# Bias rows in two one-pass parts, a reordered end of the first attention, a row-sum mean for norm 2, and low-rank rows later

**Profiler page.** One profiled execution on the slowest core, in us unless ns is written; L12 is line 12 of the kernel. 1 busy time (PEld: TensorE's weight loads), 2 busy tenths in 40 slices (PEclk: granted clock), 3 DMA queues, 4 the chain that ended last, 5 costly groups with the idle time before them and its releaser, 6 DMA issues.

```text
span 157.6 us, 3075 instructions; the slowest of 8 cores (154.9 to 157.6 us)
## 1 busy us (share of the span) xinstructions
PE 150.1 (95%) x1218; PEld 122.1 (77%) x1218; DVE 115.5 (73%) x213; ACT 90.8 (58%) x169; POOL 21.9 (14%) x27
## 2 busy tenths in 40 slices
PE   7988999999999999889999999999999998999991
PEld 7966987688878888547867599996567798878991
DVE  0167889999999695997731798467489949999442
ACT  3256889886676567659510121217689998975300
POOL 8301000000000000000000270004554403500000
PEclk9999999999999999999986999999999999999999
DMA  6699999999999999999999999899981000000002
GB/s 68 178 256 330 340 300 322 342 335 320 321 317 327 326 331 333 324 343 333 326 304 347 345 328 333 314 339 325 301 194 48 0 0 4 0 0 0 0 0 71
DMA packets 8886, 36.75 MB, mean 233 GB/s; under 512 B 868, under 2 KB 2404, under 8 KB 7112
## 3 DMA queue, kind: packets, MB, share of 16 engines
q1 hardware_dynamic: 8872, 36.55, 73.1%
HBM read 36.29 MB, written 0.26 MB: 232 GB/s over the span
## 4 chain that ended last, share of the span: by engine, by line
issue 48%; PE 37%; DMA 5%; DVE 4%; SPq 2%; POOL 1%; ACT 0%; POOLq 0%
PE banks L1063 9%; PE banks L1192 5%; DMA resid<-x_dram 5%; PE banks L1169 5%; PE banks L1071 4%; PE banks L1134 4%; DVE stats L578 1%; PE banks L1116 1%; PE banks L1091 1%; PE banks L923 1%; PE banks L1182 1%; PE banks L1104 1%; PE banks L917 1%; POOL rstd L358 1%; SPq L300 1%
## 5 line engine op out<-in xcount | busy, mean ns | idle before, releaser
L923 PE MATMUL banks<-ones 128*128 128x128 f32 x110 | 16.5, 313 | 1.0 <-DVE ones L612 1.0
L923 PEld LDWEIGHTS banks<-ones 128*128 128x128 f32 x110 | 15.6, 225 | 2.2 <-issue 1.1
L358 POOL TENSOR_TENSOR rstd<-variance,power 128x1 f32<-128x1 f32 x4 | 3.3, 818 | 89.9 <-DVE variance L585 89.9
L610 DVE SCALAR_TENSOR_TENSOR rest<-rest,rest 128x1792 f32<-128x1792 f32 x7 | 14.2, 2024 | 2.1 <-DMA rest<-rest_dram 2.0
L1063 PE MATMUL banks<-xnT,wqkv 128*128 128x128 f32 x128 | 14.7, 276 | 0.0
L1063 PEld LDWEIGHTS banks<-xnT,wqkv 128*128 128x128 f32 x128 | 14.4, 192 | 0.1
L601 DVE SCALAR_TENSOR_TENSOR keys<-banks,col_biases,keys 64x512 fp32r<-64x512 f32 x16 | 12.0, 749 | 2.5 <-ACT keys L402 2.1
L402 ACT ACTIVATE keys<-banks,col_biases 64x512 fp32r<-64x512 f32 x16 | 10.9, 681 | 4.4 <-PE banks L908 4.2
L647 DVE TENSOR_REDUCE rawmax<-banks 128x1 f32<-128x512 f32 x16 | 11.0, 687 | 0.8 <-PE banks L953 0.7
L455 ACT COPY probsT<-banks 128x512 f32<-128x512 f32 x16 | 9.4, 589 | 3.0 <-PE banks L960 2.6
L416 ACT ACTIVATE probs<-banks,negmax 128x512 f32<-128x512 f32 x16 | 10.8, 674 | 0.0
(11 more groups left out here) (178 smaller groups left out, 332.5 us busy)
## 6 DMA issues: line engine op xcount, KB each, us to landing
rest<-rest_dram SPq DMA_DIRECT2D x14, 896.0 KB, 14.5
wqkv<-wqkv_dram SPq DMA_DIRECT2D x6, 1024.0 KB, 15.4
wfc_raw<-wfc_dram SPq DMA_DIRECT2D x4, 1024.0 KB, 25.2
wpj_raw<-wpj_dram SPq DMA_DIRECT2D x4, 1024.0 KB, 28.7
wout<-wout_dram SPq DMA_DIRECT2D x1, 2048.0 KB, 34.7
wq<-wq_dram SPq DMA_DIRECT2D x1, 1024.0 KB, 10.9
wo<-wo_dram SPq DMA_DIRECT2D x1, 1024.0 KB, 18.5
ctx_raw<-ctx_dram SPq DMA_DIRECT2D x3, 256.0 KB, 6.0
```

The costliest lines, as they stand in the source:

```text
L610: dve.scalar_tensor_tensor(first[:], first[:], 0.0, second[:], ALU.mult, ALU.mult, accum_out=nansum[:, at_k:at_k + 1]).then_inc(rest_seen, 1)
L923: pe.matmul(bank[:, 0:P], ones[:], ones[:], start=True, stop=True)
```

**Timings so far.**

| what | us |
|---|---|
| median of 3 runs | 157.74 (157.49 to 158.34) |
| the profiled execution's own time | 159.42 |
| its span on the slowest core (core 5) | 157.6 |
| spans of the 8 cores | 154.9 to 157.6 |
| TensorE matmuls busy | 150.1 (95%) |
| VectorE busy | 115.5 (73%) |
| ScalarE busy | 90.8 (58%) |

**Reference program.**

```python
def _layernorm(x, axis=-1, eps=1e-05):
    m = jnp.mean(x, axis=axis, keepdims=True)
    v = jnp.var(x, axis=axis, keepdims=True)
    return (x - m) / jnp.sqrt(v + eps)

# cross attention, 16 heads of 32, x (16,64,512), ctx (16,512,384)
q = query @ Wq + bq; k = key_value @ Wk + bk; v = key_value @ Wv + bv      # split into heads
attn = softmax(clip(q @ k.T * scale, -CLAMP, CLAMP))
attn = where(any(isnan(attn)), 1.0 / Nkv, attn)
xattn = (attn @ v) @ Wo + bo

# latent attention, 32 heads of 32
out = softmax(q @ k.T * scale) @ v @ w_out + b_out                          # q, k, v = x @ w_qkv
attn = (out - mu) / sqrt(var + 1e-6) * ln_gamma + ln_beta

def qat_lora_linear(x, W, b, A, B):                                         # W to 8 bits, by its largest value
    Wq = fake_quant_weight(W)
    return x @ Wq.T + b + SCALING * (x @ A.T) @ B.T                         # rank 16

x = x + xattn(_layernorm(x), ctx_768)
x = x + attn(_layernorm(x))
x = x + qat_lora_linear(gelu(qat_lora_linear(_layernorm(x), W_fc, ...)), W_proj, ...)
```

**Patch.** The four bias rows (`b_out`, `bo`, gamma, beta) are split into a high and a low part of type fp32r, on ScalarE after head 11 and on VectorE after head 12, and each row is spread by two matmuls of that type in place of one in fp32. GpSimd clears the tile before the rows are loaded. At the end of the first attention two warming matmuls go, and the NaN sum and the transpose of outputs 2 come ahead of the weighted values of head 14. In norm 2 the sum of each row comes with the addition of the residual, its mean is taken off, and the variance is summed from the centred rows afterwards; before, both came from the statistics instructions. The last quarter of W_fc is rounded before norm 2, between the statistics of the two halves stands `scales(1)`, and the transpose of `unscale` and the first `add_lora` calls stand later in TensorE's program.

```diff
+        ones_r = place("ones_r", [P, P], F32R)
+        ones = ones_r[:].bitcast(F32)
+        rows_low = keep.over("rows_low", [P, D], F32R)
+        row_sum, row_mean, square_sum = (place(n, [P, 1]) for n in ("row_sum", "row_mean", "square_sum"))
+        rows_high = cross.over("rows_high", [P, D], F32R)
...
+            sp.wait_ge(rows_zeroed, 1)
             sp.dma_start(row_biases[0:P:LR, :], a["rows"]).then_inc(rows_loaded, DMA)
...
+            pool.memset(row_biases[:], 0.0).then_inc(rows_zeroed, 1)
...
+                if n == 11:
+                    act.wait_ge(rows_loaded, DMA)
+                    act.copy(rows_high[:], row_biases[:]).then_inc(rows_are_high, 1)
...
+                if n == 12:
+                    dve.wait_ge(rows_are_high, 1)
+                    low(rows_low[:], row_biases[:], rows_high[:], rows_are_low)
...
-            scales(1)
-
-            for half in range(2):
+            fc_last_whole()
+
+            def latent_statistics(half):
                 dve.wait_ge(y2_ready, half + 1)
                 half_statistics(y2_banks[half][:, 0:D // 2], half)
+
+            latent_statistics(0)
+            scales(1)
+            latent_statistics(1)
             moments_of_halves(2)
...
-            dve.scalar_tensor_tensor(resid[:], y_rows[:], rstd[:], resid[:], ALU.mult, ALU.add).then_inc(x_ready, 1)
+            dve.scalar_tensor_tensor(resid[:], y_rows[:], rstd[:], resid[:], ALU.mult, ALU.add, accum_out=row_sum[:]).then_inc(x_ready, 1)
             dve.wait_ge(x_ready, 3)
-
-            for half in range(2):
-                half_statistics(resid[:, half * D // 2:(half + 1) * D // 2], half)
-            moments_of_halves(3)
+            dve.tensor_scalar(row_mean[:], row_sum[:], 1.0 / D, None, ALU.mult).then_inc(mean2_ready, 1)
+            dve.wait_ge(mean2_ready, 1)
             for half in range(2):
                 cols = slice(half * D // 2, (half + 1) * D // 2)
-                dve.tensor_scalar(xn[:, cols], resid[:, cols], moments[:, 0:1], None, ALU.subtract).then_inc(xn_ready, 1)
-            fc_last_whole()
+                dve.tensor_scalar(xn[:, cols], resid[:, cols], row_mean[:], None, ALU.subtract).then_inc(xn_ready, 1)
+            dve.wait_ge(xn_ready, 6)
+            dve.scalar_tensor_tensor(y_rows[:], xn[:], 1.0, xn[:], ALU.mult, ALU.mult, accum_out=square_sum[:]).then_inc(squared, 1)
+            dve.wait_ge(squared, 1)
+            dve.tensor_scalar(variance[:], square_sum[:], 1.0 / D, NORM_EPS[3], ALU.mult, ALU.add).then_inc(eps_added, 1)
...
-            def add_bias(half):
-                pe.matmul(y_banks[half][:, 0:D // 2], ones[LR:LR + 1, :], bo_row[:, half * D // 2:(half + 1) * D // 2], start=True, stop=False)
-
-            keep_warm(2, S_ps[0])
+            def spread_row(i, to, cols, stop):
+
+                row = slice(LR * i, LR * i + 1)
+                for n, part in enumerate((rows_high, rows_low)):
+                    mm = pe.matmul(to, ones_r[row, :], part[row, cols], start=(n == 0), stop=(stop and n == 1))
+                return mm
+
             turn_probs(N - 1)
-            weighted_values(N - 2)
+            pe.wait_ge(nan_step, 2)
+            pe.matmul(S_ps[0][:, 0:1], ones[:], anynan[:], start=True, stop=True).then_inc(nan_summed, 1)
             pe.wait_ge(uniform_ready, 1)
             turn_outputs(2)
-            pe.wait_ge(rows_loaded, DMA)
-            add_bias(0)
-            pe.wait_ge(nan_step, 2)
-            pe.matmul(T_ps[0][:, 0:1], ones[:], anynan[:], start=True, stop=True).then_inc(nan_summed, 1)
+            weighted_values(N - 2)
+            pe.wait_ge(rows_are_low, 1)
+            spread_row(BO, y_banks[0][:, 0:D // 2], slice(0, D // 2), False)
             weighted_values(N - 1)
-            add_bias(1)
+            spread_row(BO, y_banks[1][:, 0:D // 2], slice(D // 2, D), False)
...
-            for i, row in enumerate((gamma_row, beta_row)):
-                pe.matmul(U[i][:], ones[LR * (2 + i):LR * (2 + i) + 1, :], row, start=True, stop=True).then_inc(rows_spread, 1)
+            for i, row in enumerate((GAMMA, BETA)):
+                spread_row(row, U[i][:], slice(0, D), True).then_inc(rows_spread, 1)
...
-                            pe.matmul(y2_banks[half][:, 0:D // 2], ones[0:1, :], bout_row[:, cols], start=True, stop=False)
+                            spread_row(BOUT, y2_banks[half][:, 0:D // 2], cols, False)
...
             hidden(0)
-            pe.wait_ge(unscale_ready, 1)
-            pe.transpose(T_ps[1][0:LR, 0:TOK], unscale[:], ident[:]).then_inc(unscale_turned, 1)
-
             pe.wait_ge(a_low, 2)
...
             hidden(1)
+            pe.wait_ge(unscale_ready, 1)
+            pe.transpose(T_ps[1][0:LR, 0:TOK], unscale[:], ident[:]).then_inc(unscale_turned, 1)
+            hidden(2)
             add_lora(0)
             add_lora(1)
-            hidden(2)
             add_lora(2)
             turn_hidden(0)
             hidden(3)
```

More of the change, by code:

```diff
@@ L89, in perceiver @@
         ident = place("ident", [P, P])
-        ones = place("ones", [P, P])
+        ones_r = place("ones_r", [P, P], F32R)
+        ones = ones_r[:].bitcast(F32)
         xn = place("xn", [P, D])
@@ L94, in perceiver @@
         row_biases = place("row_biases", [P, D])
-        bout_row, bo_row, gamma_row, beta_row = (row_biases[LR * i:LR * i + 1, :] for i in range(4))
+        rows_low = keep.over("rows_low", [P, D], F32R)
+        BOUT, BO, GAMMA, BETA = range(4)
         col_biases = place("col_biases", [P, 3, DC])
@@ L205, in perceiver @@
         y_ready, x_ready, beta_added, rows_spread = sem("y_ready"), sem("x_ready"), sem("beta_added"), sem("rows_spread")
+        rows_zeroed, rows_are_high, rows_are_low = (sem(n) for n in ("rows_zeroed", "rows_are_high", "rows_are_low"))
         piece_ready, piece_copied, lvals_zeroed, lvals_ready = (sem(n) for n in ("piece_ready", "piece_copied", "lvals_zeroed", "lvals_ready"))
@@ L208, in perceiver @@
         lsum_ready, lsum_inverted, lnormed, lturned, lturned_copied, lpv_ready, louts_ready = (sem(n) for n in ("lsum_ready", "lsum_inverted", "lnormed", "lturned", "lturned_copied", "lpv_ready", "louts_ready"))
-        y2_ready, y2_step = sem("y2_ready"), sem("y2_step")
+        y2_ready, y2_step, mean2_ready, squared = sem("y2_ready"), sem("y2_step"), sem("mean2_ready"), sem("squared")
         part_seen, wmax_ready, max_spread, allmax_turned, allmax_ready, scale_step = (sem(n) for n in ("part_seen", "wmax_ready", "max_spread", "allmax_turned", "allmax_ready", "scale_step"))
@@ L678, in choose @@
                 shape = (P, chunks.stop - chunks.start, batches.stop - batches.start, Q)
-                dve.copy_predicated(at[:, chunks, batches], T_ps[0][:, 0:1].bitcast(I32).unsqueeze(1).unsqueeze(2).to_broadcast(shape),
+                dve.copy_predicated(at[:, chunks, batches], S_ps[0][:, 0:1].bitcast(I32).unsqueeze(1).unsqueeze(2).to_broadcast(shape),
                                     uniform[:, chunks, batches].unsqueeze(3).to_broadcast(shape)).then_inc(at_ready, 1)
```

**After the run.** New time over old: 0.9882, so faster.

The changed kernel took 156.71 us, against 158.52 us for the kernel before in the same runs (medians of 19 runs each): ratio 0.9882, with a 95% interval of 0.986 to 0.9905, so it is faster by about 1.9 us, or 1.2%.

What follows compares the result with a forecast made beforehand. TensorE's program order with short handovers to VectorE and ScalarE was taken as the bound. +1.3 us (low-rank delay, norm 2 included) less 0.85 (attention end, bias rows, copies) gave about +0.4: 158.0 us, range 156.8 to 159.0.

Steps and rivals of the forecast that it cites:

- side case: End of first attention: its shortening also keeps the granted clock up, time near 156.7 us; chance of faster 0.24.
- likeliest case: Whole kernel: gains and low-rank delay sum to about +0.4 us, no change beyond half a per cent; chance 0.48.
- End of the first attention, `bo` rows and order: Before the first projection: two warming matmuls leave TensorE's path, saving 0.4 us; two-part `bo` halves save 0.4.
- The two copies in heads 11 and 12: Heads' loop of the first attention: the two added 128x512 copies were charged 0.25 us.
- `b_out`: Bias rows of `b_out`: two-part halves save 0.3 of 0.4 us, as ScalarE's copies follow closely.
- Norm 2: Norm 2: `xn` ready sooner, 17 warming matmuls unchanged, so transposes move only from 133.36 to about 132.95: -0.4 us.
- Low-rank rows later: Feed-forward: `unscale` transpose behind `hidden(1)` delays VectorE's chain and the first W_proj product about +1.3 us, norm 2's -0.4 included.

Runs made afterwards that it cites:

- the first experiments: First set of follow-up runs: four kernels, each a variation on the kernel before or the changed kernel, run beside the kernel before, which took 158.32 us there.
- a second set: Later follow-up runs: kernel before with four more warming matmuls (1.0043), changed kernel with repeated last weighted values (0.9975), beside the kernel before at 159.53 us.

**Why the prediction was wrong.**

**Main cause.** The largest part of the gain that the runs explain is that the granted TensorE clock of the slowest core no longer falls to half as the first attention's projection begins: about 0.9 of the 1.9 us. In the kernel before, the slowest of the eight cores had fallen there in 12 of 13 runs of the first experiments, and the changed kernel's in 1 of its 18. On its own core a fall makes the projection 5.55 us long in place of 3.99, so 1.56 us, and the trace shows no stretch behind it that gives any of it back. The metric gains less, because the slowest of eight cores lies behind the others without a fall too. The changed kernel with its low-rank rows put back, which had no fall in 4 runs, shows this against the kernel before: cores that kept their clock had mean spans of 153.7 us before and 151.5 there, so 2.2 less, the slowest cores 155.5 and 152.4, so 3.1 less, and the 0.9 between the two is put down to the missing falls. In single runs it looked like more: the only run of the kernel before without a fallen core took 156.74 us, against a median of 158.32, and in a second set 158.12 against 159.53.

Two further parts add to it. On a core at full clock, the change makes the path 0.55 us shorter (the terms below). And a run's time has 2.7 us beyond its slowest span (from a core's first to its last instruction) in the kernel before and 2.0 in the changed kernel, so 0.7 less, with the low-rank rows put back as without. What happens there lies outside every trace and stays open. Together that is 0.9 + 0.55 + 0.7 = 2.15 us, against 1.9 measured; the parts come from different runs, and so they need not add up better.

**The step that failed** was to treat the granted clock as a side case. The page before showed it at 0.8 and 0.6 in the two slices in question, and the forecast even gave 156.7 us as the time if the shorter end of the attention kept the clock up. But the likeliest case was summed for TensorE at full clock, with the falls at nothing, and put at 158.0 us, no change. The trace of the kernel before held the sign: the longest spans, 157.6 and 156.7 us, were those of the two cores with the lowest clocks, 0.987 and 0.989. A slow core sets the metric, and the change acted on just the stretch that precedes the fall. The side case met the measured 156.71 us in part by luck, since the 0.7 us outside the spans were in no forecast.

**The terms of the sum on a core that keeps its clock**, forecast against measured (medians of the cores' traces):

- End of the first attention, `bo` rows and order: -0.8 forecast, -1.18 measured. The order with the two warming matmuls gone is worth 0.78 by itself, twice the 0.4 charged: the warming matmuls held TensorE for 0.55 us (77.98 to 78.53), and the NaN sum, which took 0.31 behind a bias half of one row, takes 0.14 behind the transposes. The two-part bias rows gave 0.40, as forecast.
- The two copies in heads 11 and 12: +0.25 forecast, nothing measured (48.95 us from first scores to last exponential with them, 48.98 and 49.37 in two kernels without).
- `b_out`: -0.3 forecast, -0.4 measured (0.2 ahead of the first `w_out` product and 0.2 ahead of the second half's).
- Norm 2: -0.4 forecast, -0.67 measured (on the slowest cores from 5.40 to 4.73 us between the first of 17 warming matmuls and `hidden(0)`). The row of the warming matmuls runs 3.96 us to the end of the last one, but the transposes started 3.80 us behind the start of the first.
- Low-rank rows later: the forecast was +1.7, or +1.3 with norm 2's gain in it; measured +1.75 between `hidden(0)` and VectorE's copy of the transposed `unscale`. With this part alone put back the kernel took 154.37 us, ratio 0.9756 where the whole change has 0.9882. That mechanism was right: TensorE's transpose moved behind eight matmuls, VectorE waits 1.90 us for it, and everything that VectorE does afterwards in its fixed order, up to the low part that the first product with W_proj needs, is late with it: that product starts 11.89 us behind `hidden(0)` in place of 10.17, so 1.72 later.

So the sum was +0.4 where a core at full clock shows -1.18 - 0.4 - 0.67 + 1.75 - 0.05 (between the copy and the last addition) = -0.55: the gains were undersized, the loss was right, and the larger part of the result, the falls and the time outside the spans, was not in the sum. Neither norm 2 nor `b_out` was run alone; their terms are read from the traces.

**What in the change keeps the clock up** is shown only in part. The reordered end alone (ratio 0.9874) and the two-part bias rows alone (0.9909) each lower the number of the eight cores with a clock under 0.992 from 3.5 a run to about 1, and the whole change to one core in 18 runs. Four more warming matmuls in the kernel before left the slowest core fallen in 9 of 10 runs (ratio 1.0043), and 1.06 us more of 33-column matmuls in the changed kernel brought the fall back in 3 of 8 runs. In the seven falls that the traces hold, the clock fell between 0.44 us ahead of the first projection matmul and 0.77 us behind it. What exactly sets off the fall stays open. The Trainium skill (TensorE: Matmul & The Clock Gate, Part 1) says that a gate sets this clock by how busy TensorE has been of late, with half and full rate as its two states. The traces agree on the two levels, 0.50 and 1.00, but here the fall comes on an engine that the rows show as fully busy, with small matmuls.

**What the two traces seemed to show and did not.** The changed kernel's heads end 1.4 us sooner (74.6 against 76.0 us), with a shorter wait for the other inputs. A kernel with the very instructions of the kernel before, its tiles moved by 96 bytes, ended them at 74.56 us and took 158.25 us, ratio 1.0012. The changed kernel with more 33-column matmuls behind the heads ended them at 75.66 us. The arrival of the inputs differs that much between executions.

**What to carry to other kernels.**

On several cores, look at the granted clock of each one before the terms are summed: where the slowest core shows a fall, find the stretch in which it happens, and ask whether the change alters what TensorE does just ahead of it; here that was worth about 0.9 us of the metric beside the shorter path itself. When an operation is moved behind others on one engine, follow the engine that waits for it to the end of its own fixed order: the delay of 1.75 us came out almost unshortened, as 1.72. And compare two traces by stretches between marks, with a second trace of unchanged instructions to show what the executions differ by themselves. Set the gain of the slowest span beside the gain of the time, too: where they differ, a part of the result lies outside the trace, and no row explains it.

**What was unexpected of the hardware.**

Four warming matmuls inside a stretch of matmuls of 33 columns and of one-row biases, 1.08 us in all, did not keep the slowest core's clock from falling at its end (9 of 10 runs), though shortening that stretch by 0.78 us, two warming matmuls among it, made falls rarer (from 3.5 cores a run to 1.0). The cores of one chip, with the same program, do not fall together: in single executions of the kernel before none to six of the eight did. And the time that a run has beyond its slowest span changed with a few instructions, from 2.7 to 1.8 us with the reordered end alone, for a reason that no run shows.
